# Layer 2's parameter steps on VectorE: one at every group, or one at every second group

**Profile.** The page is one execution under the profiler, slowest core; times in us unless marked ns, Lnnn a source line. Parts: engine busy times, 40 slices in busy tenths (PEclk is TensorE's granted clock), DMA queues, the critical chain, the costliest instruction groups (busy, mean ns, idle before and its releaser), DMA issues.

```text
span 741.6 us, 15540 instructions
## 1 busy us (share of the span) xinstructions
PE 701.4 (95%) x6212; PEld 691.2 (93%) x6212; DVE 507.8 (68%) x728; ACT 425.3 (57%) x628; POOL 417.2 (56%) x322
## 2 busy tenths in 40 slices
PE   1989799999999999999998999999999999999992
PEld 1979799999999999999998999999999999999992
DVE  2559958576556788887866774555557878787872
ACT  1545446546677766666675555444476666666562
POOL 1758578787799435161407787888886626161100
PEclk9999999999999999999999999999999999999996
DMA  9899928979958599898899899778693579898487
GB/s 317 242 276 339 318 85 274 311 282 368 357 181 314 186 329 351 289 350 294 291 399 373 279 346 391 285 257 337 220 373 122 171 241 350 289 346 303 167 333 300
DMA packets 132117, 215.72 MB, mean 291 GB/s; under 512 B 4496, under 2 KB 112592, under 8 KB 112592
## 3 DMA queue, kind: packets, MB, share of 16 engines
q1 hardware_dynamic: 120864, 134.95, 55.7%
q10 hardware_dynamic: 11184, 79.80, 26.8%
HBM read 135.04 MB, written 79.69 MB: 290 GB/s over the span
## 4 chain that ended last, share of the span: by engine, by line
PE 83%; DVE 7%; DMA 4%; issue 2%; SPq 1%; ACT 1%; POOL 1%; ACTq 0%
PE bank L422 30%; PE bank L408 26%; PE bank L360 13%; PE bank L375 11%; PE bank L385 4%; DVE raw L685 2%; DMA raw<-L_rec_W 2%; DVE h L676 2%; DMA slot<-r_x 2%; DVE t2p L791 1%; SPq L250 0%; SPq L217 0%; ACT spread L548 0%; POOL packed L324 0%; ACT h L542 0%
## 5 line engine op out<-in xcount | busy, mean ns | idle before, releaser
L408 PE MATMUL bank<-turned,wt 128*128 128x128 f32 x2048 | 273.9, 277 | 4.0 <-DVE h L676 2.7
L408 PEld LDWEIGHTS bank<-turned,wt 128*128 128x128 f32 x2048 | 251.4, 193 | 5.8 <-issue 2.9
L422 PE MATMUL bank<-wt,h 128*128 128x128 f32 x2048 | 246.0, 275 | 0.0
L324 POOL COPY packed<-slot 128x512 f32<-128x512 f32 x171 | 202.6, 1191 | 72.9 <-PE bank L360 49.9
L422 PEld LDWEIGHTS bank<-wt,h 128*128 128x128 f32 x2048 | 236.9, 192 | 1.4
L510 ACT ACTIVATE turned<-bank 128x512 f32<-128x512 f32 x256 | 152.1, 595 | 108.3 <-PE bank L360 108.2
L676 DVE TENSOR_TENSOR h<-bank,h 128x512 f32<-128x512 f32 x192 | 131.8, 690 | 108.3 <-PE bank L408 108.3
L520 ACT ACTIVATE wt<-bank 128x512 f32<-128x512 f32 x208 | 124.0, 597 | 134.8 <-PE bank L375 128.3
L723 DVE TENSOR_TENSOR slot<-bank,spread 128x512 f32<-128x512 f32 x224 | 154.6, 691 | 51.8 <-PE bank L422 49.4
L548 ACT ACTIVATE slot<-slot 128x1024 f32<-128x1024 f32 x112 | 115.0, 1051 | 44.3 <-DVE slot L723 44.2
L324 POOL COPY packed_third<-slot 128x512 f32<-128x512 f32 x85 | 104.1, 1225 | 55.2 <-issue 28.8
(11 more groups left out here) (54 smaller groups left out, 195.0 us busy)
## 6 DMA issues: line engine op xcount, KB each, us to landing
slot<-r_x SPq DMA_DIRECT2D x64, 1024.0 KB, 9.3
out<-slot ACTq DMA_DIRECT2D x56, 1024.0 KB, 7.8
raw<-L_rec_W SPq DMA_DIRECT2D x88, 512.0 KB, 7.5
kept_w<-wt ACTq DMA_DIRECT2D x12, 1024.0 KB, 6.8
wt<-kept_w SPq DMA_DIRECT2D x12, 1024.0 KB, 4.9
out<-spread ACTq DMA_DIRECT2D x8, 1024.0 KB, 8.8
turned<-L_rec_W SPq DMA_DIRECT2D x8, 512.0 KB, 8.0
packed<-L_rec_W SPq DMA_DIRECT2D x8, 512.0 KB, 7.8
```

What stands on the lines that cost most here:

```text
L324: nc.gpsimd.tensor_copy(packed_of(half, j, t, g)[:, :, :], x_tile(half, t)[:, :, g * GC:(g + 1) * GC].rearrange("p d c -> p c d")).then_in ...
L408: mm = nc.tensor.matmul(mm_bank[g % MM_BANKS][:, c * P:(c + 1) * P], wt_c[:, g * GC + c, :], turned[g % 2][:, c, :], start=True, stop=True)
L422: mm = nc.tensor.matmul(mm_bank[g % MM_BANKS][:, c * P:(c + 1) * P], h[:, g * GC + c, t * P:(t + 1) * P], wt_c[:, g * GC + c, :], start=Tr ...
```

**Starting point.**

| what | before |
| --- | --- |
| median of 3 runs | 739.12 us (738.67 to 740.59) |
| the profiled execution | 743.37 us, span 741.6 us |
| PE / DVE / ACT / POOL busy | 95% / 68% / 57% / 56% |
| one addition, L676 | 0.69 us |
| one scaling of a lot, L685, mean | 1.49 us (1.23 in many) |
| one pack, L324, in the second chunk's first tile | 1.09 us, then 0.24 us idle |
| a group in the second chunk's first tile on TensorE | 1.33 us |
| PE's waits: L375 for L685 / L408 for L676 | 5.2 us in 5 / 2.7 us in 1 |

**Task.**

```python
B, DIM, C = (256, 512, 64)        # the kernel's x has 512 rows
h = jnp.einsum('bdc,cid->bci', x, W1) + b1[None]          # INTER = 128
h = (h - m1[None]) * (g1[None] * jax.lax.rsqrt(v1 + EPS)[None]) + be1[None]
h = jax.nn.relu(h)
y = jnp.einsum('bci,cdi->bcd', h, W2) + b2[None]
y = (y - m2[None]) * (g2[None] * jax.lax.rsqrt(v2 + EPS)[None]) + be2[None]
w = jax.nn.sigmoid(jnp.transpose(y, (0, 2, 1)))
```

**Modification.** The steps n = 0, 1, ... are taken at every second group: eight in the first chunk's second tile, eight in the second chunk's first tile and the rest in the third chunk's first tile. VectorE asks for the root at g = 3 in place of g = 1, and ScalarE takes it at g = 5 in place of g = 3. What was one step of twelve copies becomes six steps of two copies, so that there are 20 steps in place of 15.

```diff
-                        if first and half == 0 and g == 3:
+                        if first and half == 0 and g == 5:
                             root(2, prm2[5])
...
-                elif n == 10 + PARTS:
-
-                    for part in range(PARTS):
-                        rows = slice(part * PAIRS, (part + 1) * PAIRS)
-                        for k in range(CHUNKS):
-                            nc.vector.tensor_copy(t2p[rows, :, k * P:(k + 1) * P],
-                                                  part_bf[part][k * PAIRS:(k + 1) * PAIRS].rearrange(
-                                                      "p (two d) -> p two d", two=2))
-                elif n == 11 + PARTS:
+                elif n - 10 - PARTS < 2 * PARTS:
+
+                    part, ks = (n - 10 - PARTS) // 2, (n - 10 - PARTS) % 2 * 2
+                    rows = slice(part * PAIRS, (part + 1) * PAIRS)
+                    for k in range(ks, ks + 2):
+                        nc.vector.tensor_copy(t2p[rows, :, k * P:(k + 1) * P],
+                                              part_bf[part][k * PAIRS:(k + 1) * PAIRS].rearrange(
+                                                  "p (two d) -> p two d", two=2))
+                elif n == 10 + 3 * PARTS:
                     dve.wait_ge(ident_made, 2)
...
-            assert GROUPS >= 12 + PARTS
+            assert LAST_J * GROUPS // 2 >= 11 + 3 * PARTS and CHUNKS == 4
...
-                        if half == 0 and t == LAST_T:
-                            layer2_step(g)
+                        if half == 0 and t == LAST_T and g % 2 == 1:
+                            layer2_step(g // 2)
                 for j in range(1, LAST_J):
                     for t in range(TILES):
                         for g in range(GROUPS):
                             scale_next(half, j, t, g)
                             add_group(half, j, t, g, so_far(t, g))
+                            if half == 0 and t == 0 and g % 2 == 1:
+                                layer2_step(GROUPS // 2 * j + g // 2)
```

**Forecast.** VectorE was taken to set TensorE's pace in the first chunk's second tile, with TensorE full later. Savings of 3.0 + 2.7 + 1.7 - 0.5, about 6.9 us, gave 732.2 us, between 730.6 and 734.8.

**Outcome.** The kernel now needs 0.99% less time.

The changed kernel takes 732.81 us (median of 6 runs, 732.25 to 734.27), the kernel before on the same chip 740.29 us (738.67 to 742.66): a ratio of 0.9901, with a 95% interval of 0.988 to 0.9922, some 7.5 us less.

A forecast was written before the change was run, and what follows sets the result against it.

The forecast's parts named there:

- The lag in the second tile: First chunk's second tile, 2nd to 16th weight turn: VectorE slower than TensorE, 3.0 us lost, perhaps 0.5 of it staying.
- The block of copies: Twelve copies in one 5.56 us piece on VectorE exhaust four product banks; TensorE's 2.74 us wait would go.
- The clock behind the wait: Three groups after TensorE's wait take 5.70 us against 4.0 because its clock falls; 1.7 us would be saved.
- That the moved steps fit in the first tiles: First tiles: VectorE's two additions with a step or copy pair take 2.1 to 2.3 us, within two groups' 2.66.
- The way to end slower: First tiles: twelve steps lengthen GpSimd's copies by 0.7 us each, about 8.4 us, ending at 740.6; chance of slower 0.03.
- That the rest passes the saving on: Later TensorE is full, 30.0 of 30.0 us, so the whole saving of about 6.9 us reaches the end.

**Why the prediction was right.**

The forecast was a saving of 6.9 us; the kernel saved 7.5 us in one set of runs and 6.9 in another. The main cause, outright: layer 2's parameter work on VectorE no longer holds TensorE up. Before, it cost TensorE some 7.3 us at two places, 2.7 us in the first chunk's second tile and 4.6 us behind the block of twelve copies; afterwards next to nothing. With all that arithmetic left out the kernel took 733.95 us, with it in its new places 732.96 us on the same chip, and 739.88 us in its old ones.

- **The lag in the second tile (forecast 3.0 us, of which 0.5 would stay).** The forecast was that VectorE, with a step behind every group, has more work for two groups than TensorE, so that the scaled weights come late. From the first to the 16th weight turn TensorE took 29.46 us before and 26.75 after, 2.7 us less; 15 groups at TensorE's own pace of 1.77 make 26.5, so 0.2 stays. With the copies split alone it was 29.47 us, with the steps spread alone 26.55: it is the spacing that does this, not the copies. That VectorE just keeps up is in part luck. The forecast gave it 3.3 to 3.6 us of work for two groups and it has 3.56, but of other parts: most steps took 0.41 us there, where 0.73 was forecast, and scalings about 2.0, where 1.23 to 1.5 was.
- **The block of copies (forecast 2.7 us of wait).** With the copies split and a step still behind every group, the wait was gone and the kernel took 736.06 us, 3.8 us under the one before. TensorE's product was 2.9 us late before, and it is on time now.
- **The clock behind the wait (forecast 1.7 us).** Before, three groups behind the wait took 5.70 us at granted clocks of 0.81 and 0.62, now 3.99 us at 1.00. A granted clock of 0.50 for two stretches of three microseconds, seen behind a wait of 2.75 us with the copies in one block, is the lower of TensorE's levels, 1.2 GHz, and full speed is 2.4. The Trainium skill, "TensorE: Matmul & The Clock Gate", Part 1, says that a TensorE that has been idle is gated to half rate, and that this gate has no setting between half and full. The traces agree in so far as a row of eight products took 1.06 us at 1.00 and 1.92 to 2.04 us at 0.50; 0.81 and 0.62 are means over stretches that hold both.
- **The two parts need each other.** The forecast added the terms as if each could be had alone. Splitting the copies alone gave 3.8 us of the 7, spreading the steps alone none (740.58 us against 739.88): it won 2.9 us in the second tile, but carried the block to a tile where it cost 6.8 us in place of 4.6. The sum was right because the change does both.
- **That the moved steps fit in the first tiles.** They fit, with less room than forecast. The forecast took a step at 0.73 us and a pair of copies at 0.93 us; beside GpSimd's packs they mostly took 1.22 and 1.13 to 1.20 us, a cast with its subtraction 1.4 to 1.5, and two groups with a step kept VectorE busy for all of TensorE's 2.66 us. No addition came late from it.
- **The way to end slower.** It was that the steps would lengthen GpSimd's packs by 0.7 us each and starve the input turns, which would have ended at 740.6 us. The packs stayed at 1.08 to 1.10 us in the second chunk's first tile but for a few of about 1.3; it was VectorE's steps that waited. The timeline of POOL in the changed kernel, beside the steps at 83.05 and 85.71:

```profile
82.91 1.09 POOL L324 COPY packed_third<-slot 128x512 f32<-128x512 f32 x1 [0.25 <-PE bank L360]
84.24 1.09 POOL L324 COPY packed<-slot 128x512 f32<-128x512 f32 x1 [0.24 <-PE bank L360]
85.57 1.08 POOL L324 COPY packed<-slot 128x512 f32<-128x512 f32 x1 [0.24 <-PE bank L360]
```

- **That the rest passes the saving on.** The forecast was that TensorE is full later, so that all that is saved reaches the end. Nearly all does. Counted from the first weight turn of the first chunk's second tile, two traces of the changed kernel had saved 7.3 and 7.5 us by the sixth product behind that tile's last weight turn. Up to phase 2 they took 182.4 and 183.0 us in place of 189.3, 6.9 and 6.3 less. Of what was lost in between, 0.19 and 0.91 us are a wait for a scaling that a late load of W1 held up; the kernel before does not have it, and the forecast had no such term. The 9.6 us between the two profiled spans would have been a wrong measure: 2.2 us of it lie ahead of the first instruction that the change moves.

**What to carry to other kernels.**

Side work on an engine that feeds the bottleneck cost next to nothing here once each piece fitted into what that engine has over in the time that the buffers in between last. Both the piece's length and the spacing count: mending the spacing alone gave nothing, since it moved a long piece to a tighter place. What a wait of TensorE cost was the wait plus what came slow or late behind it: 2.9 us became 4.6 in one place and 6.8 in another. Read such a saving from a landmark ahead of the change to one behind it, not from the difference of two spans.

**What the runs showed of the hardware that had not been expected.**

Instructions of VectorE that work on SBUF alone take longer in these traces where a pack of GpSimd is running, or the pack takes longer: beside scalings of 1.22 us packs of 1.75 and 1.81 us stand in the second tile of the kernel before, in place of 1.09. The twelve small copies of the parameters, all of one shape, in the kernel before and then in the one with the copies in one block behind spread steps (columns: count, shortest, median and longest in ns, first and last start):

```profile
L791 DVE COPY t2p<-spread x12: 216/220/1075, 84.1 to 89.4; 32x256 bf16<-32x256 bf16 x12
```

```profile
L791 DVE COPY t2p<-spread x12: 216/221/1095, 96.4 to 103.0; 32x256 bf16<-32x256 bf16 x12
```

Most take 0.22 us, a few as long as a pack (1.09 us). The three longest of the kernel before, from the chain that ended last, and the packs of GpSimd's timeline at that time:

```profile
85.28 1.07 DVE t2p L791
86.59 1.07 DVE t2p L791
87.91 1.05 DVE t2p L791
```

```profile
85.17 1.09 POOL L324 COPY packed<-slot 128x512 f32<-128x512 f32 x1 [0.68 <-PE bank L360]
86.50 1.08 POOL L324 COPY packed<-slot 128x512 f32<-128x512 f32 x1 [0.24 <-PE bank L360]
87.83 1.04 POOL L324 COPY packed_third<-slot 128x512 f32<-128x512 f32 x1 [0.25 <-PE bank L360]
```

Each of these copies starts just behind the start of a pack and ends 0.08 to 0.09 us behind its end. The block of twelve grew from 5.56 to 6.87 us because five packs ran beside it at its new place (five copies of 0.95 to 1.10 us), at the old one three and the last of a fourth (three copies of 1.05 to 1.08 and one of 0.48).

It goes the other way as well: in the second tile most steps fell from 0.71 us to 0.41, while the scalings there rose from 1.52 to 1.78 us on the mean. Such durations can't be carried from one place of a kernel to another, and the forecast did so; what VectorE needs for two groups came out near enough because the two shifts nearly cancelled. The Trainium skill, "SBUF — State Buffer", in the section "SBUF: two separate sides", says that VectorE and GpSimd share one pair of ports as an exclusive lock: a GpSimd instruction, or a VectorE instruction in a two-port mode or with two inputs in SBUF, holds it to its end if it starts first, and the other is blocked. The traces fit it: a copy that meets a pack lasts until the pack has ended, while the additions, which read one of their inputs from a PSUM bank, take 0.67 to 0.69 us beside packs or not. No run here took the packs away to show it alone.
